# A conditioned two-block sequence kernel: value products in row groups, keys moved forward, and products of the identity in TensorE's waits

## The chip, the cores and the metric

The kernel runs on the 8 cores of one Trainium2 chip. Each core takes one eighth of the batch, and nothing is exchanged between cores. The metric is the device time in microseconds of the slowest core. An execution is profiled on every core; the profile page shows the slowest one.

## The reference

`x` is (128, 64, 256): 128 sequences of 64 tokens with 256 features, and `cond` is (128, 256). Two blocks follow each other.

```
# block 0, low-rank mixer, its factors computed from the condition
w  = gelu(layernorm(cond) @ W1 + b1) @ W2 + b2          # (B, 4 * 256 * 8)
a1, b1_, a2, b2_ = split(w, 4)                          # each (B, 256, 8)
y  = gelu(einsum(einsum(x, a1), b1_))
x  = x + einsum(einsum(y, a2), b2_)
# block 1, attention and MLP, both with RMS norm and FiLM
h  = rmsnorm(x) * norm1_w * (1 + scale1) + shift1       # scale, shift = cond @ film1_w + film1_b
P  = softmax((h Wq + bq)(h Wk + bk)^T / sqrt(256))
x  = x + (P (h Wv + bv)) Wproj + bproj
h  = rmsnorm(x) * norm2_w * (1 + scale2) + shift2
x  = x + gelu(h @ mlp_w1 + b) @ mlp_w2 + b
```

All of it is in 32-bit floating point.

## The kernel before

A core holds 16 sequences of 64 tokens as 4 chunks (`NCH`) of 256 tokens, features on the partitions. Each engine has one list of instructions written out by hand, in an order fixed at the end of its block, and semaphores tie the lists together. SyncE issues every load ahead of the work, in one queue: the head and the condition, the 16 pieces of `cond_w2` (0.5 MB each, with `x` after the fourth), `film0`, the fused weights' inputs `qk` and `vp`, then `mlp_w1`, `film1` and `mlp_w2`.

TensorE's list has four parts.

1. The mixer. `factor(m, k, odd)` multiplies one piece of `cond_w2` as it lands. Around these stand `a_transpose`, `to_rank`, `order_b` and `from_rank` for the two low-rank steps; each waits for ScalarE or VectorE to bring the product before it out of PSUM.
2. The first norm and FiLM. `film_products(0)`, `score_weights` (Wq Wk^T), `value_weights` (Wv Wproj), `mean_square(0, c)` and `bias_products` run while `film1` is still on its way. Then come `film_products(1)`, which waits for that transfer, `bias_transpose`, `mean_square(0, 1)` and `keys(0)`. `keys(c)` is h1 times the fused score weight; `values(c)` is h1 times the fused value weight. Both need `norm_film(0, c)` of VectorE, which needs `inv_rms(0, c)` of ScalarE, which needs `mean_square(0, c)`.
3. Attention by chunk: `score_products`, then `row_max` (VectorE), `exp_scores` (ScalarE), `normalize` (VectorE), `probs_transpose` (TensorE), `probs_evacuate` (ScalarE, L484), `attend` (TensorE, L990), `attended` (VectorE, L701: adds the attention's result to x). A chunk has 256 tokens in two tiles of 128 partitions (`TT`), and in each tile two sequences of 64. `pt_sb` holds each 128 x 128 block of transposed probabilities with zeros off the two 64 x 64 diagonal blocks; GpSimd clears it (L396), ScalarE writes the two diagonal blocks with one instruction each, and `attend(c)` is four products of 128 rows, 128 weight columns and 128 moving columns.
4. The MLP: `up(n)` and `down(n)`, 16 tiles of each. Its products are split into three (`three`, L800 to L802) and stand one behind another from `up(0)` to the end. `up(0)` needs `low_h2(1)` of VectorE.

A 32-bit product shows in the trace as two records on TensorE (PE) and two weight loads (PEld).

Of the kernel before, what the change touches and what calls it, by code (L numbers as in the profile page):

```python
# [27 lines left out]
P = 128  # L28
# [25 lines left out]
def build_program(nc):  # L54
# [17 lines left out]
    with ctx:  # L72
# [29 lines left out]
        pt_sb = [later(3, NCH * TT * (VC + T) + c * TT * P, TT, P) for c in range(NCH)]  # L102
# [88 lines left out]
        ps_c = [ctx.enter_context(nc.psum_tensor(f"ps_c{c}", [P, BANK], F32)) for c in range(NCH)]  # L191
# [17 lines left out]
        film_ps = [ps.rearrange("p (w k b) -> p w k b", w=2, k=KT) for ps in film_turned_ps]  # L209
        v_ps = [[ps_q[2 * (c % 2) + j][:, 0:VC] for j in range(TT)] for c in range(NCH)]  # L210
# [39 lines left out]
        pt_cleared = sem("pt_cleared")  # L250
# [114 lines left out]
        def _(pool):  # L365
# [18 lines left out]
            def gain(f, c):  # L384

                if f == 0:
                    pool.wait_ge(x1_done, c + 1)
                else:
                    pool.wait_ge(x2_done, KT * (c + 1))
# [4 lines left out]
            pool.wait_ge(factor_mm, 4)  # L394
            for c in range(NCH):
                pool.memset(pt_sb[c][:, :, :], 0.0).then_inc(pt_cleared, 1)  # L396
# [6 lines left out]
        def _(act):  # L403
# [37 lines left out]
            def square(n, c):  # L441
                if n == 0:
                    act.wait_ge(x1_done, c + 1)
                else:
                    act.wait_ge(x2_done, KT * (c + 1))
# [34 lines left out]
            def probs_evacuate(c):  # L480
                act.wait_ge(pt_turned, c + 1)
                act.wait_ge(pt_cleared, NCH)
                for w in SEQS:
                    act.activation(pt_sb[c][w, :, w], ps_c[c][w, 0:TT * T].rearrange("p (j q) -> p j q", j=TT),  # L484
                                   ACT.Copy).then_inc(pt_out, 1)
# [30 lines left out]
            g_evacuate()  # L516
            square(0, 1)
            inv_rms(0, 0)
# [55 lines left out]
        def _(dve):  # L574
# [120 lines left out]
            def attended(c):  # L695

                dve.wait_ge(att_mm, c + 1)
                dve.wait_ge(gain_done[0], c + 1)
                dve.wait_ge(sq_done[0], c + 1)
                for k in range(KT):  # L700
                    dve.scalar_tensor_tensor(x1[c][:, k, :], half(ps_c[c], k), att_bias[:, k:k + 1],  # L701
                                             x1[c][:, k, :], ALU.add, ALU.add).then_inc(x2_done, 1)
# [32 lines left out]
            mixed(3)  # L735
            square_sum(0, 1)
            bias_evacuate()
            norm_film(0, 0)
            film_evacuate(1)
            bias_vectors()  # L740
            square_sum(0, 2)
# [29 lines left out]
            low(1, 1)  # L771
            low_h2(1)
            attended(2)
            attended(3)
            square_sum(1, 2)
# [21 lines left out]
        def _(pe):  # L797
# [188 lines left out]
            def attend(c):  # L986
                pe.wait_ge(pt_out, len(SEQS) * (c + 1))
                for d in range(KT):
                    for j in range(TT):
# [175 lines left out]
```

## Time and profile before

| | us |
|---|---|
| median of 3 runs | 127.69 (127.67 to 127.78) |
| profiled execution, its own time | 128.06 |
| its slowest core, core 5, first to last instruction | 126.3 |
| its fastest core, core 2 | 121.7 |
| TensorE busy on core 5 | 109.0 (86%) |
| VectorE, ScalarE, GpSimd busy on core 5 | 57.3, 57.9, 11.9 |

The profiled execution spends 1.76 us outside the span of its slowest core, and its own time is 0.37 us above the median of the runs. TensorE has by far the most work, so what counts is where it waits and at which clock it runs. Two levels of the granted clock occur: 1.00 is 2.4 GHz, 0.50 is 1.2 GHz; a stretch between them has parts at both.

### The profile page before, as it was taken

How to read it: one execution, taken by the hardware profiler on the slowest of the kernel's cores; microseconds unless marked ns; L12 is line 12 of the kernel's file. 1: busy time of each engine (PE TensorE's matmuls, PEld its weight loads, DVE VectorE, ACT ScalarE, POOL GpSimd, SP SyncE). 2: the span in 40 equal slices, each digit the busy share in tenths (PEclk: the TensorE clock that was granted, in tenths of full speed). 3: DMA queues.
4: the chain of work that ended last, by engine and by line, in shares of the span. 5: the costliest groups of instructions: out<-in, count | busy, mean ns of one | idle time of the engine just before them, and what ended most of it. 6: DMA issues, size and time to landing. Idle time of an engine off the chain costs nothing.

```text
span 126.3 us, 1855 instructions; the slowest of 8 cores (121.7 to 126.3 us)
## 1 busy us (share of the span) xinstructions
PE 109.0 (86%) x686; PEld 77.6 (61%) x686; DVE 57.3 (45%) x135; ACT 57.9 (46%) x124; POOL 11.9 (9%) x26
## 2 busy tenths in 40 slices
PE   0498679789979949999999759999999999999990
PEld 0473133134427718877788448888888888888860
DVE  1620011000115855968657697193884328333452
ACT  4520000025613457597776878699994222223200
POOL 6000000000030940000007003300000000000000
PEclk9999999999999996899999995999999999999999
DMA  1898999999999940000000000000000004000004
GB/s 39 203 298 275 343 354 319 341 359 357 315 352 340 344 191 13 3 5 3 0 0 0 5 0 0 0 0 0 0 0 0 5 0 166 0 0 0 3 0 166
DMA packets 4088, 15.15 MB, mean 120 GB/s; under 512 B 472, under 2 KB 488, under 8 KB 3696
## 3 DMA queue, kind: packets, MB, share of 16 engines
q1 hardware_dynamic: 4080, 15.04, 36.0%
q8 instruction: 5, 0.08, 0.3%
q14 instruction: 3, 0.02, 0.1%
HBM read 13.99 MB, written 1.05 MB: 119 GB/s over the span
## 4 chain that ended last, share of the span: by engine, by line
PE 57%; DMA 30%; SPq 5%; DVE 4%; issue 1%; ACT 0%
DMA film_raw<-film 17%; DMA stream<-cond_w 13%; PE ps_c L949 7%; PE ps_q L801 6%; PE ps_q L800 6%; PE ps_q L802 6%; PE ps_q L965 6%; PE ps_c L802 6%; PE ps_c L801 6%; PE ps_c L800 6%; PE ps_c L990 3%; SPq L347 3%; PE ps_c L942 2%; PE ps_c L975 2%; DVE gz L720 1%
## 5 line engine op out<-in xcount | busy, mean ns | idle before, releaser
L503 ACT ACTIVATE x_sb<-ps_q,head_sb 128x512 f32<-128x512 f32 x16 | 11.1, 695 | 17.0 <-PE ps_q L802 17.0
L873 PE MATMUL ps_q<-stream,hid 128*32 128x256 f32 x128 | 13.9, 550 | 2.5 <-DMA stream<-cond_w 2.4
L800 PE MATMUL ps_q<-h_hi,w_hi 128*128 128x512 f32 x32 | 13.0, 407 | 0.0
L711 DVE TENSOR_TENSOR gelu_lo<-x_sb,gelu_hi 128x512 fp32r<-128x512 f32 x16 | 11.0, 691 | 4.3 <-ACT x_sb L503 3.1
L801 PE MATMUL ps_q<-h_hi,w_lo 128*128 128x512 f32 x32 | 12.7, 397 | 0.0
L802 PE MATMUL ps_q<-h_lo,w_hi 128*128 128x512 f32 x32 | 12.6, 393 | 0.0
L801 PE MATMUL ps_c<-gelu_hi,w_lo 128*128 128x512 f32 x32 | 12.5, 389 | 0.0
L802 PE MATMUL ps_c<-gelu_lo,w_hi 128*128 128x512 f32 x32 | 12.5, 389 | 0.0
L800 PE MATMUL ps_c<-gelu_hi,w_hi 128*128 128x512 f32 x32 | 12.4, 389 | 0.0
L392 POOL TENSOR_TENSOR stream<-stream,film_sb 128x512 f32<-128x512 f32 x8 | 8.7, 1103 | 33.5 <-DVE stream L701 30.2
L873 PEld LDWEIGHTS ps_q<-stream,hid 128*32 128x32 f32 x128 | 3.7, 135 | 10.8 <-DMA stream<-cond_w 6.9
L614 DVE COPY a_sb<-ps_c 128x256 f32<-128x256 f32 x2 | 0.8, 425 | 20.4 <-PE ps_c L886 20.4
L949 PE MATMUL ps_c<-stream,g_sb 128*128 128x256 f32 x32 | 9.1, 436 | 0.0
L965 PE MATMUL ps_q<-vp_sb,stream 128*128 128x257 f32 x32 | 7.8, 386 | 0.0
L949 PEld LDWEIGHTS ps_c<-stream,g_sb 128*128 128x128 f32 x32 | 6.7, 215 | 1.1
L708 DVE CAST gelu_hi<-x_sb 128x512 fp32r<-128x512 f32 x8 | 3.4, 426 | 8.8 <-ACT x_sb L503 8.8
L800 PEld LDWEIGHTS ps_q<-h_hi,w_hi 128*128 128x128 f32 x32 | 6.3, 196 | 1.3
L802 PEld LDWEIGHTS ps_q<-h_lo,w_hi 128*128 128x128 f32 x32 | 6.1, 192 | 1.3
L801 PEld LDWEIGHTS ps_q<-h_hi,w_lo 128*128 128x128 f32 x32 | 6.2, 192 | 1.2
L801 PEld LDWEIGHTS ps_c<-gelu_hi,w_lo 128*128 128x128 f32 x32 | 6.0, 188 | 1.3
L800 PEld LDWEIGHTS ps_c<-gelu_hi,w_hi 128*128 128x128 f32 x32 | 6.0, 188 | 1.3
L802 PEld LDWEIGHTS ps_c<-gelu_lo,w_hi 128*128 128x128 f32 x32 | 6.0, 188 | 1.2
(122 smaller groups left out, 172.1 us busy)
## 6 DMA issues: line engine op xcount, KB each, us to landing
stream<-cond_w SPq DMA_DIRECT2D x16, 512.0 KB, 17.1
stream<-mlp_w SPq DMA_DIRECT2D x2, 1024.0 KB, 22.2
x_sb<-x_t SPq DMA_DIRECT2D x1, 1024.0 KB, 13.1
film_raw<-film SPq DMA_DIRECT2D x2, 512.0 KB, 19.9
out_t<-gz SPq DMA_DIRECT2D x4, 256.0 KB, 2.1
qk_sb<-qk_t SPq DMA_DIRECT2D x1, 512.0 KB, 19.1
vp_in_sb<-v_t_proj SPq DMA_DIRECT2D x1, 512.0 KB, 19.3
head_sb<-cond_head SPq DMA_DIRECT2D x1, 306.0 KB, 3.3
```

Of the source, the lines that this page charges most:

```text
L347: sp.dma_start(w2c_sb(m)[:, k, odd], w2c_d[m, k, odd]).then_inc(w2c_in[m][k][odd], 16)
L392: pool.tensor_tensor(per_seq(to), per_seq(x1[c]), of_film(f, 0, c), ALU.mult).then_inc(gain_done[f], 1)
L503: act.activation(gelu_f[:, n % UR, :], u_slot[n % UR][:, :], ACT.Gelu, bias=cols["mlp_b1"][:, j:j + 1]).then_inc(gelu_done, 1)
L708: dve.tensor_copy(gelu_hi[:, n % UR, :], gelu_f[:, n % UR, :]).then_inc(gelu_hi_done, 1)
L711: dve.tensor_tensor(gelu_lo[:, n % UR, :], gelu_f[:, n % UR, :], f32(gelu_hi[:, n % UR, :]), ALU.subtract).then_inc(gelu_lo_done, 1)
L800: pe.matmul(outp, w_hi, r_hi, start=start, stop=False)
L801: pe.matmul(outp, w_lo, r_hi, start=False, stop=False)
L802: return pe.matmul(outp, w_hi, r_lo, start=False, stop=stop)
L873: last = pe.matmul(factor_ps[m][32 * g:32 * g + 32, :], hid[:, k, odd, :], w2c_sb(m)[:, k, odd, g, :], start=False, stop=ends)
L949: last = pe.matmul(half(ps_c[c], e), g_sb[:, k, e * P:(e + 1) * P], h1[c][:, k, :], start=(k == 0), stop=(k == KT - 1))
L965: last = pe.matmul(v_ps[c][j], h1[c][:, k, j * P:(j + 1) * P], vp_sb[:, k, :], start=(k == 0), stop=(k == KT - 1))
L990: last = pe.matmul(ps_c[c][:, d * C + j * P:d * C + (j + 1) * P], v_sb[c][:, j, d * P:(d + 1) * P], pt_sb[c][:, j, :], start=True, stop=True)
```

## The change

- `attend` works on a pair of chunks. For each chunk, feature half and token tile it issues two products of 64 rows, 128 weight columns and 64 moving columns, one for each sequence of the tile; one sequence lies in partitions 0 to 63 and the other in 64 to 127, so the two use different row groups of TensorE. They write to different PSUM banks of the pair. Nothing multiplies the zeros any more; `pt_sb` is half as wide and isn't cleared.
- `probs_evacuate` is one instruction for all 128 partitions instead of two for 64. `attended` waits for both chunks of the pair and is four instructions of 128 x 128 instead of two of 128 x 256.
- `mean_square(0, 0)` stands ahead of `value_weights`; `keys(0)`, `mean_square(0, 1)` and `bias_transpose` stand ahead of `film_products(1)`; `values(0)` ahead of `film_transpose(1)`. ScalarE and VectorE have `inv_rms(0, 0)` and `norm_film(0, 0)` earlier, and `film_evacuate(1)` and `low(1, 1)` later.
- `keep_busy(n)` issues n products of a 128 x 128 block of ones with the identity into a PSUM bank that nobody reads then. There are 13 up to `order_b(0)`, 8 from there to `order_b(1)`, 5 ahead of `probs_transpose(3)` and 1 ahead of the last `attend`.

```
-        pt_sb = [later(3, NCH * TT * (VC + T) + c * TT * P, TT, P) for c in range(NCH)]
+        pt_sb = [later(3, NCH * TT * (VC + T) + c * TT * T, TT, T) for c in range(NCH)]
...
-        ps_c = [ctx.enter_context(nc.psum_tensor(f"ps_c{c}", [P, BANK], F32)) for c in range(NCH)]
+        ps_chunks = ctx.enter_context(nc.psum_tensor("ps_c", [P, NCH, BANK], F32))
+        ps_c = [ps_chunks[:, c, :] for c in range(NCH)]
...
+        def attended_ps(c, k, j):
+            at = (c % PC) * C + k * P + j * T
+            return ps_chunks[:, PC * (c // PC):PC * (c // PC + 1), at:at + T]
...
-            pool.wait_ge(factor_mm, 4)
-            for c in range(NCH):
-                pool.memset(pt_sb[c][:, :, :], 0.0).then_inc(pt_cleared, 1)
...
             def probs_evacuate(c):
                 act.wait_ge(pt_turned, c + 1)
-                act.wait_ge(pt_cleared, NCH)
-                for w in SEQS:
-                    act.activation(pt_sb[c][w, :, w], ps_c[c][w, 0:TT * T].rearrange("p (j q) -> p j q", j=TT),
-                                   ACT.Copy).then_inc(pt_out, 1)
+                act.activation(flat(pt_sb[c]), ps_c[c][:, 0:TT * T], ACT.Copy).then_inc(pt_out, 1)
...
             g_evacuate()
+            inv_rms(0, 0)
             square(0, 1)
-            inv_rms(0, 0)
             vp_evacuate()
...
             def attended(c):
-                dve.wait_ge(att_mm, c + 1)
+                dve.wait_ge(att_mm, PC * (c // PC + 1))
                 dve.wait_ge(gain_done[0], c + 1)
                 dve.wait_ge(sq_done[0], c + 1)
                 for k in range(KT):
-                    dve.scalar_tensor_tensor(x1[c][:, k, :], half(ps_c[c], k), att_bias[:, k:k + 1],
-                                             x1[c][:, k, :], ALU.add, ALU.add).then_inc(x2_done, 1)
+                    for j in range(TT):
+                        x1_j = x1[c][:, k, j * P:(j + 1) * P].rearrange("p (w q) -> p w q", q=T)
+                        dve.scalar_tensor_tensor(x1_j, attended_ps(c, k, j), att_bias[:, k:k + 1], x1_j, ALU.add,
+                                                 ALU.add).then_inc(x2_done, 1)
...
             mixed(3)
+            norm_film(0, 0)
             square_sum(0, 1)
             bias_evacuate()
-            norm_film(0, 0)
+            square_sum(0, 2)
+            bias_vectors()
             film_evacuate(1)
-            bias_vectors()
-            square_sum(0, 2)
             low(0, 0)
...
             low_h2(0)
-            low(1, 1)
             low_h2(1)
             attended(2)
             attended(3)
+            low(1, 1)
             square_sum(1, 2)
...
-            def attend(c):
-                pe.wait_ge(pt_out, len(SEQS) * (c + 1))
-                for d in range(KT):
-                    for j in range(TT):
-                        last = pe.matmul(ps_c[c][:, d * C + j * P:d * C + (j + 1) * P], v_sb[c][:, j, d * P:(d + 1) * P],
-                                         pt_sb[c][:, j, :], start=True, stop=True)
-                last.then_inc(att_mm, 1)
+            def attend(p):
+                pe.wait_ge(pt_out, PC * (p + 1))
+                for i in range(PC):
+                    for d in range(KT):
+                        for j in range(TT):
+                            for n, w in enumerate(SEQS):
+                                c = PC * p + i
+                                at = i * C + d * P + j * T
+                                last = pe.matmul(ps_c[PC * p + n][:, at:at + T], v_sb[c][w, j, d * P:(d + 1) * P],
+                                                 pt_sb[c][w, j, :], start=True, stop=True)
+                    last.then_inc(att_mm, 1)
...
+            def keep_busy(n, ps=ps_q[0]):
+                for _ in range(n):
+                    pe.matmul(ps[:, 0:P], ones_f[:, :], ident[:, :], start=True, stop=True)
...
+            pe.wait_ge(const_done, 1)
+            keep_busy(2)
             a_transpose(0)
+            keep_busy(2)
             to_rank(0)
             factor_open(2)
             for k in range(KT):
                 for odd in range(2):
                     factor(1, k, odd)
+                    keep_busy(2)
             order_b(0)
+            keep_busy(1)
             factor(2, 0, 0)
             from_rank(0)
             factor(2, 0, 1)
+            keep_busy(2)
             factor(2, 1, 0)
             factor_open(3)
+            keep_busy(1)
             factor(2, 1, 1)
+            keep_busy(2)
             factor(3, 0, 0)
             a_transpose(1)
             factor(3, 0, 1)
             to_rank(1)
             factor(3, 1, 0)
+            keep_busy(1)
             factor(3, 1, 1)
+            keep_busy(2)
             order_b(1)
             film_products(0)
             from_rank(1)
             film_transpose(0)
             score_weights()
+            mean_square(0, 0)
             value_weights()
-            mean_square(0, 0)
             bias_products()
+            keys(0)
+            mean_square(0, 1)
+            bias_transpose()
             film_products(1)
-            bias_transpose()
-            mean_square(0, 1)
-            keys(0)
             mean_square(0, 2)
+            values(0)
             film_transpose(1)
-            values(0)
             keys(1)
...
             attend(0)
-            attend(1)
             keys(3)
             values(3)
             mean_square(1, 0)
             score_products(3)
             probs_transpose(2)
             mean_square(1, 1)
+            keep_busy(5)
             probs_transpose(3)
-            attend(2)
-            attend(3)
+            keep_busy(1)
+            attend(1)
             for n in range(0, 4):
                 up(n)
```

## Rows read from the trace of the kernel before

**Rows 1.** The cores: span, then mean granted clock.

```profile
core 3: 125.6 us, clock 0.959
...
core 5: 126.3 us, clock 0.973
```

**Rows 2.** Windows of core 5: length, busy time by engine, granted clock, DMA share, GB/s.

```profile
12.00:27.00 15.00, 11.30 (x76) 3.52 (x78) 0.85 (x2) 0.85 (x3) 0.00 (x0) 1.00 0.99 337
...
48.00:51.20 3.20, 3.20 (x10) 2.52 (x9) 1.85 (x5) 2.45 (x5) 0.00 (x0) 0.54 0.01 5
...
75.80:79.00 3.20, 2.98 (x11) 2.79 (x12) 2.37 (x6) 2.60 (x4) 1.04 (x1) 0.50 0.00 0
79.00:122.00 43.00, 43.00 (x191) 35.58 (x191) 21.42 (x37) 21.43 (x34) 1.04 (x1) 1.00 0.03 13
```

**Rows 3.** Core 5, chain that ended last: start, length, what.

```profile
47.39 0.31 PE ps_q L864 x2
47.71 0.46 PE ps_c L942 x2
48.17 3.19 PE ps_c L949 x8
51.36 0.65 PE ps_c L942 x2
...
53.86 1.73 PE ps_c L949 x8
```

**Rows 4.** Core 5, TensorE in order of time, first waits.

```profile
36.14 0.64 PE L873 MATMUL ps_q<-stream,hid 128*32 128x256 f32 x8 [0.43 <-DMA stream<-cond_w]
...
46.75 0.64 PE L929 MATMUL ps_c<-film_raw,head_sb 128*32 128x128 f32 x16 [1.85 <-DMA film_raw<-film]
```

**Rows 5.** Core 5, VectorE in order of time, end of `norm_film(0, 1)`.

```profile
51.01 0.69 DVE L658 TENSOR_TENSOR stream<-stream,film_sb 128x512 f32<-128x512 f32 x1
```

**Rows 6.** Core 3, a window, and a product of its TensorE in order of time.

```profile
37.00:43.00 6.00, 5.97 (x39) 3.84 (x40) 1.93 (x7) 1.01 (x2) 0.80 (x4) 0.50 0.98 342
...
49.52 1.96 PE L949 MATMUL ps_c<-stream,g_sb 128*128 128x256 f32 x8 [0.57 <-DVE stream L658]
```

**Rows 7.** Core 5, TensorE in order of time, attention and its end.

```profile
63.35 0.45 PE L983 MATMUL ps_c<-ident,stream 64*64 64x64 f32 x8
63.73 0.69 PE L975 MATMUL ps_c<-stream 128*64 128x64 f32 x16
64.35 2.05 PE L990 MATMUL ps_c<-stream 128*128 128x128 f32 x16
66.23 1.89 PE L949 MATMUL ps_c<-stream,g_sb 128*128 128x256 f32 x8
...
73.43 0.45 PE L983 MATMUL ps_c<-ident,stream 64*64 64x64 f32 x8 [1.51 <-DVE stream L692]
74.22 1.16 PE L990 MATMUL ps_c<-stream 128*128 128x128 f32 x8 [0.34 <-ACT stream L484]
76.02 2.07 PE L990 MATMUL ps_c<-stream 128*128 128x128 f32 x8 [0.64 <-ACT stream L484]
```

**Rows 8.** Core 5, ScalarE and VectorE ahead of the last value products.

```profile
75.40 0.57 ACT L484 ACTIVATE stream<-ps_c 64x128 f32<-64x128 f32 x2
...
65.54 1.77 DVE L701 SCALAR_TENSOR_TENSOR stream<-ps_c,att_bias,stream 128x256 f32<-128x256 f32 x4 [0.40 <-PE ps_c L990]
...
75.83 0.69 DVE L662 TENSOR_TENSOR h_lo<-stream,h_hi 128x512 fp32r<-128x512 f32 x1
```

**Rows 9.** Core 5, products in row groups of 32, and their weight loads.

```profile
38.49 1.15 PE L916 MATMUL ps_c<-y_sb,b_sb 32*128 32x256 f32 x16
39.56 0.33 PE L935 MATMUL ps_q<-ident,film_rows 128*128 128x128 f32 x1
...
38.48 0.74 PEld L916 LDWEIGHTS ps_c<-y_sb,b_sb 32*128 32x128 f32 x16 [0.20 <-ACT b_sb L435]
```

**Rows 10.** Core 0, a window of the late stage.

```profile
73.00:79.40 6.40, 6.16 (x19) 5.25 (x20) 2.40 (x6) 4.11 (x7) 2.09 (x2) 0.51 0.00 0
```

More of the change, by code:

```diff
@@ L249, in build_program @@
         fused_step = sem("fused_step")
-        pt_cleared = sem("pt_cleared")
         film_mm = [sem(f"film{f}_mm") for f in range(2)]
@@ L388, in gain @@
                 else:
-                    pool.wait_ge(x2_done, KT * (c + 1))
+                    pool.wait_ge(x2_done, KT * TT * (c + 1))
                 pool.wait_ge(film_done[f], 2 * KT)
@@ L444, in square @@
                 else:
-                    act.wait_ge(x2_done, KT * (c + 1))
+                    act.wait_ge(x2_done, KT * TT * (c + 1))
                 if c >= 2:
```

## The prediction

> **What bounds the kernel now.** I read the cores first. They end far apart, from 121.7 us on core 2 to 126.3 us on core 5, though their work is the same [rows 1]. So something outside the work differs, and the metric takes the worst. The windows of the granted clock come next. From 79 us to 122 us TensorE is busy without a break at 1.00; before that, two stretches of core 5 stand at about half, 48.0 to 51.2 us and 75.8 to 79.0 us [rows 2]. The reader is to see that both begin shortly after TensorE had waited. Ahead of the first it waited 1.85 us for `film1` [rows 4], ahead of the second 1.51, 0.34 and 0.64 us for the softmax and its evacuation [rows 7]. Other cores fall elsewhere: core 3 runs from 37 to 43 us at 0.50 [rows 6], core 0 from 73 to 79.4 us at 0.51 [rows 10]. Last I read TensorE in order of time for the end of each stage. Up to 36.14 us it waits for the last piece of `cond_w2` [rows 4]; from there on its own work and these waits set the end, so a microsecond saved on it is a microsecond of the span.
>
> **Step 1, keys moved ahead of film1.** On core 5 the 1.85 us wait [rows 4] is filled with `keys(0)` and what follows, provided that h1 of chunk 0 is ready then. With `mean_square(0, 0)` one product group earlier (1.73 us, the length of a group of this size [rows 3]) and `norm_film(0, 0)` ahead of two other VectorE instructions, it is. The wait held the clock down as well: `keys(0)` took 3.19 us in the low stretch against 1.73 us for `keys(1)`, and `mean_square(0, 2)` took 0.65 us against 0.46 us [rows 3]. That is 1.46 + 0.19 us. Together 3.5 us.
>
> What is late next is `keys(1)`. Its h1 is done at 51.70 us, 3.5 us after `mean_square(0, 1)` ended at 48.17 us [rows 3, 5]; that chain (norm on ScalarE, a weight split on both engines, then two VectorE instructions) keeps its order. In the new list TensorE has less between these two points: `bias_transpose` 0.31, `film_products(1)` 0.64, `mean_square` 0.46, `values(0)` 1.73, one small transpose of about 0.1, in all 3.2 us [rows 3, 4]. So a wait of 0.3 to 0.5 us appears ahead of `keys(1)`. I take 0.4, and step 1 gives 3.1 us on core 5. On core 3 film1 was no wait; there only the 0.57 us ahead of `keys(0)` [rows 6] goes, and 0.2 us are left.
>
> **Step 2, value products in row groups.** Before, a pair of chunks was 8 products, 16 records, 1.88 us from start to next start, 0.118 us a record [rows 7]. Now it is 16 products, 32 records. The trace has no product of 64 rows with 128 weight columns and 64 moving columns. Its neighbours are: 0.039 us a record for 64-column products in two column groups, 0.048 us for 64 x 64 x 64 (both [rows 7]), and 0.067 us for four row groups with 256 moving columns [rows 9]. Below, 32 x 0.039 is 1.25 us; above, if the two row groups didn't overlap at all, the old pace stays and it is 32 x 0.118 = 3.8 us. I take 0.050, nearest to the 64 x 64 x 64 row, since that has the same rows and moving columns: 1.6 us a pair, 0.3 us less than before.
>
> The row on loads is the one to weigh. 16 loads of 32 x 128 took 0.74 us, and so at most 0.046 us each [rows 9]. The Trainium skill (TensorE: Matmul & The Clock Gate, section LDWEIGHTS) says that a load takes the number of its columns divided by 1.2 GHz, however few its rows, which is 107 ns for 128 columns. By that, if loads went one after another, a pair would take 3.4 us instead of 1.6 us, and the whole forecast would be 3.6 us higher for both pairs. The trace doesn't bear this out for loads into different row groups.
>
> **Step 3, VectorE in attended.** Four instructions of 128 x 256 took 1.77 us [rows 8]. Eight of half the size are between 1.77 us (cost by elements) and twice that (cost by instruction); I take 2.2 us. They start only when the pair is done, some 0.8 us later for the first chunk. Behind them on VectorE are `square_sum(1, 0)`, `normalize(2)`, `square_sum(1, 1)` and then `row_max(3)`, which has to follow `score_products(3)` at once because the whole late chain hangs on it. The hiding work is `keys(3)`, `values(3)` and what TensorE does after 66.23 us [rows 7]. I count nothing, and 0.5 us as the upper bound if the cover runs out. The cleared buffers on GpSimd lay beside other work and give nothing.
>
> **Step 4, the late waits.** From `probs_transpose(3)` at 73.43 us the chain was: second evacuation of ScalarE ended at 75.97 us (two instructions, 0.57 us [rows 8]), last value products begun at 76.02 us and, with their share at the low clock, 2.07 us long [rows 7]; the next product (`up(0)`) starts behind them at 78.09 us. `up(0)` also needs `low_h2(1)`, which ended at 76.52 us [rows 8], so it isn't the limit. Now the evacuation is one instruction, 0.27 us shorter, so the pair starts 2.3 us after `probs_transpose(3)`; at 1.6 us it ends at 3.9 us, where it was 4.66. That is 0.75 us. If the clock also stays up, the first products of `up(0)` don't run at half speed: 78.09 to 79.0 us at 0.50 [rows 2] is 0.9 us, half of which, 0.5 us, comes back.
>
> The 5 idle products have 10 records. At the pace of a 128 x 128 x 128 product (0.118 us a record [rows 7]) they take 1.2 us, inside the wait of 1.51 us. At the low level 2.07 us for 8 records [rows 7] makes 2.6 us, which is 1.1 us too long; that is the price if the clock has fallen by then. The single one costs nothing ahead of a wait. About 1.6 us of waiting stay empty, between it and the evacuation, so I don't count on the clock holding on every core.
>
> **Step 5, the early idle products.** Up to `order_b(0)` there are 13: 3.1 us at 1.00, 6.7 us at the low level. TensorE idles 15.00 - 11.30 = 3.7 us from 12 to 27 us [rows 2], so at the high level they fit and at the low one they push the list by up to 3.0 us. The durations there show the low level for most of core 5 (though the column says 1.00), so the push is possible; but full-size products may bring the clock up earlier, and then the other work of the stage shrinks too. The 8 later ones take 1.9 us at 1.00. The end of this stage is set by the last piece of `cond_w2` at 36.14 us [rows 4]. I take 0. The other thing they may do is keep the stretch from 37 to 43 us of core 3 at 1.00, worth up to half of 6 us [rows 6].
>
> **The sum.** Core 5: 126.3 - 3.1 - 0.3 - 0.75 - 0.5 = 121.65 us. Core 3, if its early stretch stays low: 125.6 - 0.2 - 0.3 - 0.75 - 0.5 = 123.85 us. Eight cores draw the place of the low stretches, and the slowest counts. I expect one core to keep one such stretch, worth 1.5 us above core 5's clean sum (half of a 3.2 us stretch [rows 2]): 123.2 us. With 1.76 us outside the span and 0.37 us off for the median of the runs, 124.6 us.
>
> **The rivals.**
> The clock isn't held. Core 3's early stretch stays and the late one too. The late pair then runs at the low level, 3.2 us instead of 1.6, and 0.5 us of `up(0)` isn't regained: 123.85 + 2.1 = 125.95, with the same offsets 127.3 us. For it speaks the empty 1.6 us; against it, that waits shorten everywhere. Chance 0.15.
> Early products push the start, at the low level. 3.0 us late at `order_b(0)`, part of it caught up before 36.14 us; I leave 2.0 us: 126.6 us. For it: the last piece was already waited for only 0.43 us on core 5 [rows 4], so little slack is left behind the push. Chance 0.12.
> The weight loads bind, the one that ends slower. Both pairs go at 0.118 us a record: 64 x 0.068 = 4.4 us more, 129.0 us. It decides from 124.6 to 127.95, that is from 0.050 + 3.35 / 64 = 0.102 us a record. The 46 ns at most of a 32-row load speak against it [rows 9]. Chance 0.06.
> The change does nothing that can be measured: what step 1 saves returns as other waits on VectorE, between 127.4 and 127.95 us. Chance 0.04.
> All is recovered, on all cores: 121.65 + 1.4 = 123.0 us. That lies in my case, for which 0.63 is left, own range 122.6 to 126.0 us.
>
> **Range and chances.** 122.6 to 127.2 us leaves out the loads, part of the unheld clock and little below. A difference of 0.2% (0.26 us) is about what a measurement of this kernel can tell from none. Faster by more 0.87 (my case, most of the two next), within it 0.05, slower 0.08.
>
> **What the profile would show.** Step 1: no wait ahead of L929's second group, `keys(0)` at 1.7 us, a wait of 0.3 to 0.5 us ahead of `keys(1)`. Step 2: 32 records of the attend line in 1.3 to 2.1 us. Step 3: `row_max(3)` within 0.2 us of `score_products(3)`. Step 4: `probs_transpose(3)` not behind the idle products, no 0.50 after it, 3.9 us to `up(0)`. Step 5: the last `cond_w2` product still waiting for its transfer on every core. I am wrong if the low stretches only move, or if that last product starts late.

## The result, and the profile after

The changed kernel took 131.31 us (median of 4 runs, 130.35 to 142.0), the kernel before in the same session 127.73 us. The ratio is 1.0241, 95% interval 1.0162 to 1.0319: 2.4% slower, and clear of no change. The prediction was 124.6 us, with a range up to 127.2 us. Some executions, the 142.0 among them, ran with one die at a lower clock or more than 1.5% above the fastest of their kernel: they count in the medians but in no ratio, and where too few others were left there is no ratio.

The profiled execution took 131.61 us. These are its cores; those of the kernel before are in [rows 1].

```profile
core 0: 123.9 us, clock 1.000
...
core 2: 129.8 us, clock 0.969
...
core 7: 128.8 us, clock 0.956
```

Core 0 is the only one below its time of before (125.1 us), and the only one whose recorded clock never fell. To see where the time lies, each core's trace is cut at four instructions: **A** up to the end of the last product with `cond_w2`; **B** from there to the start of `keys(1)`; **C** to the start of `probs_transpose(3)`; **D** to the start of `up(0)`; **E** from there to the end. Means over the eight cores, in us, worked out from the rows of TensorE in order of time:

| | A | B | C | D | E | mean span | slowest |
|---|---|---|---|---|---|---|---|
| before | 36.05 | 15.39 | 19.73 | 4.30 | 48.67 | 124.14 | 126.3 |
| after | 37.77 | 15.27 | 19.95 | 5.10 | 49.77 | 127.86 | 129.8 |
| after, core 0 | 36.98 | 14.91 | 19.96 | 4.09 | 47.96 | 123.9 | |
| after, core 2 | 39.47 | 15.16 | 19.95 | 5.24 | 49.98 | 129.8 | |

The mean core lost 3.7 us: 1.7 in A, 0.1 back in B, 0.2 in C, and 1.9 in D and E together. The late stage of core 2, TensorE in order of time (start, length, line, out<-in, count, idle time before):

```profile
72.91 1.28 PE L1036 MATMUL ps_q<-ident,ones_f 128*128 128x128 f32 x10
74.58 0.45 PE L985 MATMUL ps_c<-ident,stream 64*64 64x64 f32 x8 [0.40 <-DVE stream L692]
74.96 0.49 PE L1036 MATMUL ps_q<-ident,ones_f 128*128 128x128 f32 x2
76.74 3.14 PE L997 MATMUL ps_c<-stream 64*128 64x64 f32 x32 [1.29 <-ACT stream L485]
79.82 0.79 PE L802 MATMUL ps_q<-h_hi,w_hi 128*128 128x512 f32 x1
80.41 0.63 PE L803 MATMUL ps_q<-h_hi,w_lo 128*128 128x512 f32 x1
```

and windows of the same core (columns as in [rows 2]):

```profile
72.90:76.70 3.80, 2.15 (x21) 1.69 (x19) 3.60 (x8) 2.90 (x11) 0.00 (x0) 1.00 0.00 0
76.70:83.40 6.70, 6.66 (x41) 5.77 (x42) 3.34 (x10) 2.93 (x5) 2.27 (x2) 0.55 0.01 2
```

The same on core 0:

```profile
71.85 0.45 PE L985 MATMUL ps_c<-ident,stream 64*64 64x64 f32 x8 [0.40 <-DVE stream L692]
72.23 0.49 PE L1036 MATMUL ps_q<-ident,ones_f 128*128 128x128 f32 x2
74.00 2.00 PE L997 MATMUL ps_c<-stream 64*128 64x64 f32 x32 [1.29 <-ACT stream L485]
75.94 0.50 PE L802 MATMUL ps_q<-h_hi,w_hi 128*128 128x512 f32 x1
76.27 0.39 PE L803 MATMUL ps_q<-h_hi,w_lo 128*128 128x512 f32 x1
```

Three things are to be seen against [rows 7]. Before, chunk 2's value products filled a part of the wait (0.34 us idle, 1.16 us work, 0.64 us idle). Now both chunks stand behind the last evacuation, and 1.29 us are empty in one piece. All 32 records follow the wait, where only 8 of 128 x 128 x 128 did: at full clock D is 4.09 us. And on core 2 TensorE then runs some 6.7 us at about half clock, where the low stretch of core 5 was 3.2 us [rows 2]: the pair takes 3.14 instead of 2.00 us and the up products 0.63 instead of 0.39 us each. Core 0 had the same waits and kept its clock. Stretches of that length did exist before ([rows 10], core 0). In the window from 66 to 90 us every core of before had a mean clock below 1.00, 0.93 on six cores and 0.86 on cores 0 and 6; now it is 0.86 on seven and 1.00 on core 0.

In B, TensorE of core 0:

```profile
45.82 1.96 PE L951 MATMUL ps_c<-stream,g_sb 128*128 128x256 f32 x8 [0.63 <-DVE stream L658]
...
51.89 1.97 PE L951 MATMUL ps_c<-stream,g_sb 128*128 128x256 f32 x8 [0.46 <-DVE stream L658]
```

The wait ahead of `film1` [rows 4] is gone, on all eight cores, but `keys(0)` waits 0.63 us (1.27 us on core 5) and `keys(1)` 0.46 us.

### The profile page after: what moved, and what is told of

The parts are those of the page before. It is cut to its first block, busy times and chain, and to the rows that moved or that the text cites. A ratio compares the mean times of both kernels' runs of the same rounds, so it can differ in the third digit from the quotient of the medians.

```text
span 129.8 us, 2023 instructions; the slowest of 8 cores (123.9 to 129.8 us)
## 1 busy us (share of the span) xinstructions
PE 113.3 (87%) x772; PEld 83.6 (64%) x772; DVE 59.1 (46%) x143; ACT 56.7 (44%) x120; POOL 12.0 (9%) x22
## 4 chain that ended last, share of the span: by engine, by line
PE 55%; DMA 15%; SPq 15%; DVE 9%; issue 3%; ACT 1%; DVEq 0%
DMA film_raw<-film 15%; SPq L353 14%; PE ps_q L802 6%; PE ps_q L803 6%; PE ps_q L804 6%; PE ps_c L951 6%; PE ps_c L803 5%; PE ps_c L802 5%; PE ps_c L804 5%; PE ps_q L967 4%; PE ps_c L997 4%; DVE stream L658 3%; DVE stream L655 2%; PE ps_c L977 2%; PE ps_c L944 2%
## 5 line engine op out<-in xcount | busy, mean ns | idle before, releaser
L875 PE MATMUL ps_q<-stream,hid 128*32 128x256 f32 x128 | 12.0, 452 | 5.4 <-DMA stream<-cond_w 5.1
L398 POOL TENSOR_TENSOR stream<-stream,film_sb 128x512 f32<-128x512 f32 x8 | 9.8, 1247 | 70.9 <-DVE film_sb L635 41.3
L802 PE MATMUL ps_q<-h_hi,w_hi 128*128 128x512 f32 x32 | 13.7, 429 | 0.0
L804 PE MATMUL ps_q<-h_lo,w_hi 128*128 128x512 f32 x32 | 13.2, 412 | 0.0
L1036 PEld LDWEIGHTS ps_q<-ident,ones_f 128*128 128x128 f32 x54 | 8.0, 208 | 4.6 <-issue 4.4
L1036 PE MATMUL ps_q<-ident,ones_f 128*128 128x128 f32 x54 | 10.2, 313 | 0.0
L875 PEld LDWEIGHTS ps_q<-stream,hid 128*32 128x32 f32 x128 | 2.7, 116 | 10.9 <-DMA stream<-cond_w 10.3
L951 PE MATMUL ps_c<-stream,g_sb 128*128 128x256 f32 x32 | 7.9, 390 | 1.1 <-DVE stream L658 1.1
L499 ACT ACTIVATE gelu_hi<-ps_q,head_sb 128x512 fp32r<-128x512 f32 x8 | 5.5, 689 | 4.9 <-PE ps_q L804 4.7
L951 PEld LDWEIGHTS ps_c<-stream,g_sb 128*128 128x128 f32 x32 | 5.7, 189 | 2.6 <-issue 1.9
## 6 DMA issues: line engine op xcount, KB each, us to landing
vp_in_sb<-v_t_proj SPq DMA_DIRECT2D x1, 512.0 KB, 20.1
```

The costliest lines, as they stand in the source:

```text
L398: pool.tensor_tensor(per_seq(to), per_seq(x1[c]), of_film(f, 0, c), ALU.mult).then_inc(gain_done[f], 1)
L499: act.activation(gelu_hi[:, n % UR, :], u_slot[n % UR][:, :], ACT.Gelu, bias=cols["mlp_b1"][:, j:j + 1]).then_inc(gelu_hi_done, 1)
L802: pe.matmul(outp, w_hi, r_hi, start=start, stop=False)
L804: return pe.matmul(outp, w_hi, r_lo, start=False, stop=stop)
L875: last = pe.matmul(factor_ps[m][32 * g:32 * g + 32, :], hid[:, k, odd, :], w2c_sb(m)[:, k, odd, g, :], start=False, stop=ends)
L951: last = pe.matmul(half(ps_c[c], e), g_sb[:, k, e * P:(e + 1) * P], h1[c][:, k, :], start=(k == 0), stop=(k == KT - 1))
```

## The experiments

There were eighteen runs of sixteen kernels, in five sessions, each beside the kernel before (medians 128.55, 128.13, 127.81, 127.90 and 127.25 us). A to E are means over the cores of the profiled execution; the ratio is to the kernel before, with its 95% interval.

| session, kernel | median us | ratio | A | B | C | D | E |
|---|---|---|---|---|---|---|---|
| 1 no_idle | 131.51 | | 36.56 | 15.25 | 19.95 | 5.75 | 50.76 |
| 1 no_early | 129.69 | 1.013 (1.003 to 1.024) | 36.33 | 14.91 | 19.95 | 5.32 | 50.25 |
| 1 only_early | 128.75 | | 36.59 | 14.55 | 19.73 | 4.02 | 48.79 |
| 1 only_late | 127.69 | 0.989 (0.949 to 1.029) | 36.47 | 15.01 | 19.73 | 3.50 | 48.56 |
| 2 old_attend | 126.69 | 0.979 (0.972 to 0.987) | 37.25 | 14.93 | 19.81 | 3.50 | 47.99 |
| 2 old_order | 130.04 | 1.021 (1.013 to 1.029) | 37.20 | 14.45 | 19.88 | 4.30 | 49.36 |
| 2 only_rows | 131.20 | 1.012 (1.004 to 1.020) | 36.80 | 14.47 | 19.88 | 5.77 | 49.91 |
| 2 only_keys | 130.64 | 1.014 (1.007 to 1.021) | 37.09 | 15.22 | 19.81 | 4.23 | 48.49 |
| 3 fill_wait | 127.63 | 1.001 (0.996 to 1.006) | 37.10 | 15.12 | 19.95 | 4.09 | 48.03 |
| 3 split_rows | 127.84 | | 37.10 | 15.22 | 19.96 | 3.23 | 48.16 |
| 3 idle_only | 126.09 | 0.986 (0.982 to 0.990) | 37.23 | 14.37 | 19.73 | 3.50 | 48.03 |
| 4 gain_waits | 125.58 | 0.988 (0.982 to 0.994) | 36.96 | 14.31 | 19.81 | 3.50 | 48.01 |
| 4 early_double | 129.00 | 1.016 (1.011 to 1.022) | 38.37 | 14.64 | 19.73 | 4.14 | 48.40 |
| 4 split_best | 125.94 | 0.991 (0.986 to 0.995) | 37.39 | 14.82 | 19.87 | 3.22 | 48.00 |
| 4 idle_only_2 | 125.93 | 0.991 (0.987 to 0.996) | 37.32 | 15.00 | 19.73 | 3.50 | 47.98 |
| 5 gain_no_early | 124.91 | 0.987 (0.980 to 0.994) | 36.32 | 14.33 | 19.81 | 3.50 | 48.00 |
| 5 gain_waits_2 | 125.27 | 0.990 (0.986 to 0.994) | 37.33 | 14.43 | 19.81 | 3.50 | 48.00 |

half_moving took 129.18 us in its profiled execution and has no ratio.

### Are the idle products to blame?

First the idle products alone, taken out or put in. no_idle leaves out all of them, no_early the 21 up to `order_b(1)`; only_early and only_late put one of the two groups into the kernel before.

```
-            keep_busy(5)      # no_idle: these, and all the early ones too
...
-            keep_busy(1)
```

> The changed kernel without any idle product. Theory L (the loss sits at the late value products, whose clock falls to 0.50 for about 7 us on most cores, idle products or not): the low stretch stays on all cores, post-load part about 90 us, and only the late start of the mixer's end goes, so 129.5 to 130.5 us. Theory E (the early idle products push the loads' use and the start by 1.5 us): 129.5 us or below, with the last product of cond_w2 back at 36.5 us at most on every core. Rival H (the idle products hold the clock where they can): without them more cores fall, 131.5 us or more.

> The changed kernel without the 21 early idle products; the 6 late ones stay. Theory E: the last product of cond_w2 starts 1 to 1.5 us earlier in the mean of the cores and the time falls by as much, to 129.5 to 130 us. Rival N (the later landing in the changed kernel is spread of the memory between executions, not the idle products): no change, 130.5 to 131.5 us, and the last product stays at 37 us in the mean.

> The kernel before with only the 21 early idle products. Theory E: last product of cond_w2 at 37 us in the mean instead of 35.7, 129 us. Rival N: 127.7 us. Rival H (they hold the clock from 15 to 43 us): stretches at 0.50 ahead of 45 us vanish on cores 3 and 7 and the time falls by 1 us to 126.7.

> The kernel before with only the 6 late idle products. [...] Rival (the idle products themselves move the fall to a worse place): low stretches of about 7 us on most cores, 129 us or more.

Without any idle product D and E together are larger by another 1.6 us (5.75 and 50.76; only_rows below, also without them, has 0.8 us), so the late ones helped in the changed kernel too. In the kernel before the late ones did just what they are for: D was 3.50 us on all eight cores, against 4.30 us. Dropping the early ones left D and E at 5.32 and 50.25 us. So the idle products were not what made the kernel slow late; for A the four kernels left it open.

### Which of the other two parts?

The late idle products stay, and one part at a time goes back (old_attend: value products, evacuation and `attended` as before; old_order: the lists around `film1` as before), or one part stands alone in the kernel before.

```
-            attend(1)          # old_attend
+            attend(2)
+            attend(3)
...
-            keys(0)            # old_order: back behind film_products(1)
```

> The changed kernel with the value products, their clearing, evacuation and additions as before. Theory L: the late low stretch is at most 3.4 us on nearly all cores, 2 us or more come back: 128 to 129 us. Rival (the row groups are innocent, the loss is early and in the keys' order): 130.5 us or more.

> The changed kernel with the old order of keys, film1 and norm on all three engines. Theory K (the new order gains nothing since VectorE's norm_film(0, 0) collides with GpSimd's gain and takes 1.4 instead of 0.7 us, and keys(1) waits 0.46 us): within 0.7 us of the changed kernel. Rival (the new order hides film1 and is worth 1 us or more): 132 us or more.

> The kernel before with only the row groups. Theory L: the pair takes 1.93 us at the high clock and 3.1 to 3.9 at the low one, low stretches of about 7 us late on most cores, 129 to 130 us. Rival (row groups cost nothing by themselves): 127.0 to 128.0 us.

> The kernel before with only the keys moved ahead. Theory K: 127.0 to 128.0 us, the wait for film1 replaced by two waits of 0.4 to 0.6 us for VectorE. Rival (as I predicted): 125.5 us or less, since no stretch at 0.50 starts near 48 us on the slowest core.

This named the part that costs. With the old value products and everything else changed, the kernel is 2.1% faster than before, more than was expected, and the clock stands at 0.997 to 1.000 on every core. With row groups alone it is 1.2% slower, and D is 5.76 or 5.77 us on all eight cores. The order around `film1` made no difference to speak of (1.021 without it, 1.024 with it). Alone it cost 1.4%, which neither side of its expectation had, and why is open: against the trace of before its B is 0.2 us shorter and its D and E 0.3 us, while A, which the new order doesn't touch, is 1.0 us longer. (`low(1, 1)` of VectorE stands later in every kernel with row groups and goes back with them; it wasn't tried alone.) The late stage of core 4 of old_attend, TensorE in order of time:

```profile
72.61 0.45 PE L990 MATMUL ps_c<-ident,stream 64*64 64x64 f32 x8 [0.40 <-DVE stream L699]
72.98 0.49 PE L1036 MATMUL ps_q<-ident,ones_f 128*128 128x128 f32 x2
73.39 1.16 PE L997 MATMUL ps_c<-stream 128*128 128x128 f32 x8
75.19 1.16 PE L997 MATMUL ps_c<-stream 128*128 128x128 f32 x8 [0.64 <-ACT stream L491]
76.11 0.48 PE L807 MATMUL ps_q<-h_hi,w_hi 128*128 128x512 f32 x1
```

and of core 3 of only_rows, which has no idle product:

```profile
72.02 0.45 PE L985 MATMUL ps_c<-ident,stream 64*64 64x64 f32 x8 [1.51 <-DVE stream L692]
74.18 3.68 PE L997 MATMUL ps_c<-stream 64*128 64x64 f32 x32 [1.71 <-ACT stream L485]
77.79 0.79 PE L802 MATMUL ps_q<-h_hi,w_hi 128*128 128x512 f32 x1
```

In the first the last evacuation is followed by 1.16 us of work, in the second by 3.68 us.

### The empty wait, the binding into pairs, and the price of a record

Undoing the row groups changes the records, the binding of two chunks and the wait together. Four kernels part them. fill_wait fills the empty wait of the changed kernel. split_rows keeps the row groups but frees chunk 2's products, which then go into another PSUM tile as soon as their own evacuation is done. half_moving halves the moving columns of the value products; it leaves out half of the queries' results. idle_only is the kernel before with all idle products.

```
-            keep_busy(1)                       # fill_wait
+            keep_busy(6)
...
+            attend(1, [0])                     # split_rows
             keep_busy(1)
-            attend(1)
+            attend(1, [1])
...
-                pt_sb[c][w, j, :], ...         # half_moving
+                pt_sb[c][w, j, 0:T // 2], ...
```

> The changed kernel with 6 instead of 1 idle products ahead of the last value products, which fills the empty wait of 1.3 us there with 1.2 us of work. Theory W (the empty wait lets the clock fall): the clock stays at 1.00 late on all cores, up(0) starts 4.1 us after probs_transpose(3), 127 to 128.5 us. Rival R (the row-group products themselves count for too little, wait or not): low stretches of about 7 us stay on most cores, 130 us or more.

> The changed kernel with the last pair split: chunk 2's row-group products write to two free banks of the MLP and run ahead of the wait, only chunk 3's behind it. Theory P (binding the chunks in pairs is what makes the late chain longer): up(0) starts 3.1 to 3.3 us after probs_transpose(3) at the high clock, where it is 4.1 in the changed kernel and 3.5 with the old products, and fewer cores have a low stretch, 127.5 to 129 us. Rival R: the record of row groups at 1.00 is there, but the clock falls as before, 5 us or more to up(0) on most cores, 130 us or more.

> The kernel before with all 27 idle products and nothing else. If the three parts add up (row groups +2.5, keys +0.5, idle products -1 to -1.5 us in the mean span of the cores): mean span 123.0 to 123.5 us, up(0) 3.5 us after probs_transpose(3) on every core, ratio 0.98 to 0.99. Rival (the idle products only help together with the keys' order, since the wait for film1 is empty in the old one): low stretches from 46 us on some cores, ratio 0.99 to 1.01.

> The changed kernel with value products of 32 instead of 64 moving columns; half of the queries' results are left out. It is for the price of a record. If the weight loads bind (128 columns each, one after another), a pair of 32 records stays at 1.93 us at the high clock, 0.060 us a record. If the moving columns bind without overlap of the two row groups, it falls to about half, 1.0 us.

fill_wait, core 0, TensorE in order of time:

```profile
71.57 0.45 PE L985 MATMUL ps_c<-ident,stream 64*64 64x64 f32 x8 [0.40 <-DVE stream L692]
71.95 1.60 PE L1036 MATMUL ps_q<-ident,ones_f 128*128 128x128 f32 x12
73.73 2.00 PE L997 MATMUL ps_c<-stream 64*128 64x64 f32 x32 [0.17 <-ACT stream L485]
75.66 0.50 PE L802 MATMUL ps_q<-h_hi,w_hi 128*128 128x512 f32 x1
```

With ten more records in the wait the mean granted clock is 1.000 on all eight cores; the slowest reads

```profile
core 3: 126.1 us, clock 1.000
```

(This column says little of the first 20 us: there 8 records of a `cond_w2` product take 1.08 us at times and 0.64 us later, under the same 1.00.) Over all ten executions of fill_wait 5 of 80 cores have a mean clock under 0.99; in those of the changed kernel other than the 142.0 it is 27 of 32. D became 4.09 us everywhere and E 48.03 us. The kernel went from 1.024 to 1.001. So the low stretch hung on the empty 1.29 us, though core 0 shows that they don't bring it each time, and that stretch cost the mean core 5.10 + 49.77 - 4.09 - 48.03 = 2.75 us. What stays, 4.09 against the 3.50 us of idle_only, is the binding of the chunks and the price of the records. split_rows separates these two, core 0:

```profile
71.11 0.45 PE L988 MATMUL ps_c<-ident,stream 64*64 64x64 f32 x8 [0.40 <-DVE stream L695]
71.59 1.11 PE L1001 MATMUL ps_q<-stream 64*128 64x64 f32 x16
72.63 0.49 PE L1042 MATMUL ps_q<-ident,ones_f 128*128 128x128 f32 x2
73.26 1.11 PE L1001 MATMUL ps_c<-stream 64*128 64x64 f32 x16
```

With 16 records behind the last evacuation D is 3.19 or 3.20 us on seven cores, 0.9 us less than bound in pairs and 0.3 us less than the old products. Row groups alone were thus no loss; binding the two chunks was. In the time of the whole kernel the 0.3 us can't be seen: split_best below stands at 0.991, idle_only at 0.986 and 0.991.

half_moving tells what a record costs. Its first pair on core 0, TensorE and its weight loads, and the next products:

```profile
62.00 1.98 PE L997 MATMUL ps_c<-stream 64*128 64x32 f32 x32
63.91 1.99 PE L951 MATMUL ps_c<-stream,g_sb 128*128 128x256 f32 x8
...
62.00 1.86 PEld L997 LDWEIGHTS ps_c<-stream 64*128 64x128 f32 x32
```

and in the changed kernel itself, core 0:

```profile
62.62 2.00 PE L997 MATMUL ps_c<-stream 64*128 64x64 f32 x32
64.55 1.99 PE L951 MATMUL ps_c<-stream,g_sb 128*128 128x256 f32 x8
...
62.00 0.55 PEld L977 LDWEIGHTS ps_c<-stream 128*64 128x64 f32 x16
62.62 1.86 PEld L997 LDWEIGHTS ps_c<-stream 64*128 64x128 f32 x32
```

From start to next start the pair takes 1.91 us with 32 moving columns and 1.93 us with 64: 0.060 us a record either way. What is the same in both is the row of the loads, 32 in 1.86 us, at most 58 ns each. So the moving side doesn't set the pace, and neither does a fixed time for each record: the score products go at 0.039 us a record [rows 7]. What fits is that the loads of 128 columns do, one behind the other even when they go to different row groups. That is argued, not shown: no kernel had value products with fewer weight columns, and the 128-column loads of [rows 9], into row groups of 32, took at most 46 ns. The Trainium skill (TensorE: Matmul & The Clock Gate, section LDWEIGHTS) says that a load's time goes by its columns and not by its rows. In kind the trace agrees: 16 loads of 128 rows and 64 columns took 0.55 us, at most 34 ns each, less than the 58 ns of 64 rows and 128 columns. Its figure, columns divided by 1.2 GHz or 107 ns, is nearly twice the 58 ns measured here at a granted clock of 1.00, and the measurement decides.

### The order around film1, and the early idle products

In the changed kernel GpSimd's four gain products run at the same time as `norm_film(0, 0)`. gain_waits (the old value products, the new order, all idle products) holds the second to fourth gain back until that norm is done. early_double has 42 early idle products instead of 21, on the kernel before with the late ones left out. split_best is split_rows with the old order and 2 idle products in the wait, idle_only_2 repeats idle_only.

```
+                if (f, c) == (0, 1):           # gain_waits, in gain()
+                    pool.wait_ge(h_done[0], 1)
...
-            keep_busy(2)                       # early_double, each early call
+            keep_busy(4)
...
+            attend(1, [0])                     # split_best
+            keep_busy(2)
+            attend(1, [1])
```

> The changed kernel with the old value products (as in old_attend), and GpSimd's second to fourth gain held until norm_film(0, 0) is done. Theory K (GpSimd's gain and VectorE's norm_film(0, 0) slow each other): the second instruction of norm_film(0, 0) takes 0.7 instead of 1.42 us, the 0.63 us wait ahead of keys(0) goes, and keys(0) starts 8.2 us after the last cond_w2 product instead of 8.84; but keys(1) still hangs on the norm chain behind mean_square(0, 1), so its start gains at most 0.6 us, 14.3 us. Rival: both take the same time apart, 8.84 and 14.91 stay.

> The kernel before with 42 instead of 21 early idle products, nothing else. Theory E (they push the stage): last cond_w2 product ends at 38 us or later in the mean of the cores, mostly without a wait for its transfer. Rival N (spread of the loads): 36.5 to 37.2 us as in the kernels with 21, with the wait for its transfer merely shorter.

> All idle products (2 instead of 1 ahead of the last value products), the old keys' order, row groups with the last pair split. By the account: keys(1) 14.3 us after the last cond_w2 product, up(0) 3.2 to 3.3 us after probs_transpose(3), all clocks at 1.00, mean span 0.15 us below idle_only, ratio to before 0.98 to 0.99. Rival (row groups let the clock fall even without an empty wait): low stretches late on two cores or more, ratio 0.99 to 1.0.

> The kernel before with all 27 idle products again, beside split_best on the same chip: ratio 0.983 to 0.990 as the first time, for the comparison of the two.

VectorE and GpSimd of the changed kernel, core 0, in order of time:

```profile
43.53 0.69 DVE L655 TENSOR_TENSOR stream<-stream,rstd 128x512 f32<-128x512 f32 x1
44.26 1.42 DVE L658 TENSOR_TENSOR stream<-stream,film_sb 128x512 f32<-128x512 f32 x1
45.60 1.26 DVE L649 TENSOR_TENSOR row<-sq 128x256 f32<-128x256 f32 x1
...
41.44 5.14 POOL L398 TENSOR_TENSOR stream<-stream,film_sb 128x512 f32<-128x512 f32 x4 [38.51 <-DVE film_sb L635]
```

and of gain_waits, core 0:

```profile
42.48 0.69 DVE L664 TENSOR_TENSOR stream<-stream,rstd 128x512 f32<-128x512 f32 x1
43.21 0.69 DVE L667 TENSOR_TENSOR stream<-stream,film_sb 128x512 f32<-128x512 f32 x1
43.82 0.42 DVE L658 TENSOR_TENSOR row<-sq 128x256 f32<-128x256 f32 x1
...
44.07 3.25 POOL L401 TENSOR_TENSOR stream<-stream,film_sb 128x512 f32<-128x512 f32 x3 [2.50 <-DVE stream L667]
```

The same instruction is 0.69 us alone and 1.42 us beside GpSimd, the small sum 0.42 and 1.26 us. With GpSimd held back the wait ahead of `keys(0)` is gone and B is 14.24 us on seven cores, against 14.91 us on the undisturbed cores of the changed kernel and 14.32 us in the old order. The Trainium skill (GPSIMD Engine Reference, section 1, Specifications) says that GpSimd shares its SBUF interfaces with VectorE and contends with VectorE instructions that read two SBUF inputs. The rows agree in kind, but how much is lost varies. The product with `rstd` kept its 0.69 us here beside GpSimd, and took 0.97 us in the kernel before, where it also began beside GpSimd (core 0):

```profile
44.94 0.97 DVE L655 TENSOR_TENSOR stream<-stream,rstd 128x512 f32<-128x512 f32 x1
...
41.01 4.36 POOL L392 TENSOR_TENSOR stream<-stream,film_sb 128x512 f32<-128x512 f32 x4 [3.29 <-DVE film_sb L635]
```

early_double shows what idle products can cost. On core 0 the last `cond_w2` product, at 38.94 us, follows without a wait:

```profile
38.94 0.64 PE L880 MATMUL ps_q<-stream,hid 128*32 128x256 f32 x8
39.50 1.16 PE L1036 MATMUL ps_q<-ident,ones_f 128*128 128x128 f32 x8
```

So it is on all eight cores, and A is 38.37 us: with 42 of them TensorE's own list sets the end of the stage. With 21 that product still waits for its transfer on six to eight cores of a kernel.

idle_only and its repeat also tell what the wait ahead of `film1` was worth. This product group of idle_only, core 0, and then of idle_only_2, core 5, with `keys(0)` behind it:

```profile
46.19 0.64 PE L936 MATMUL ps_c<-film_raw,head_sb 128*32 128x128 f32 x16 [0.90 <-DMA film_raw<-film]
```

```profile
47.46 0.65 PE L936 MATMUL ps_c<-film_raw,head_sb 128*32 128x128 f32 x16 [1.79 <-DMA film_raw<-film]
...
48.73 3.57 PE L956 MATMUL ps_c<-stream,g_sb 128*128 128x256 f32 x8
```

All eight cores of idle_only waited there, 0.42 to 1.50 us, and B was still 14.32 us on seven of them: `keys(0)` and `keys(1)` were not ready any sooner. Only on core 5 of idle_only_2 did B reach 16.93 us, and there the clock fell; core 6, with the same wait (1.80 us) and a full clock, has 15.13 us. On these cores the wait itself is thus worth up to 0.8 us, the fall that can follow it 1.8 us.

Last, the best of B without the early products, beside a repeat.

```
-            keep_busy(2)                       # gain_no_early: every early call
```

> gain_waits without the 21 early idle products. Theory E (they push the stage by 0.6 us in the mean and their hold on the clock is worth little): last cond_w2 product back at 36.5 us in the mean, mean span 122.1 to 122.5 us, median 0.3 to 0.6 us below gain_waits_2. Rival H (they hold the clock from 37 us on): one or two cores have a stretch at 0.50 between 36 and 46 us, the slowest core is 1 to 3 us behind the mean, median 0.5 us or more above gain_waits_2.

> gain_waits again, beside gain_no_early on the same chip: ratio to the kernel before 0.980 to 0.992, all clocks at 1.00 from 37 us on, mean span 122.7 us.

A is 36.32 without and 37.33 us with them, but the times overlap: 124.91 and 125.27 us, intervals 0.980 to 0.994 and 0.986 to 0.994.

## Why the prediction was wrong

By its own steps, the forecast for core 5 against core 2 as measured (worked out from [rows 1, 3, 4, 7] and the tables above): A 36.8 against 39.5 us; B 13.8 against 15.2; C 19.4 against 19.95; D 3.6 against 5.2; E 48.05 against 50.0. Together 121.65 against 129.8 us; of the 8.1 us between them 1.5 us had been set aside for one low stretch.

**Step 4 failed, and is the main cause.** The step said that the pair starts 2.3 us after `probs_transpose(3)` and ends at 3.9 us, 0.75 us less than before, and that the clock gives 0.5 us back. At full clock the start came slightly earlier (2.15 us) and the end was 4.15 us. But it compared with a core at half clock. It also took the end of the old products, 78.09 us, for the start of `up(0)`, which began before that, 4.32 us after `probs_transpose(3)` and not 4.66 us; so its own numbers give 0.4 us and not 0.75 us. Before, core 5:

```profile
77.75 0.77 PE L800 MATMUL ps_q<-h_hi,w_hi 128*128 128x512 f32 x1
```

At equal clock the old value products with the idle products have their `up(0)` at 3.50 us and the changed ones at 4.09 us: a loss of 0.6 us, shown by idle_only and fill_wait. What was missed is that binding chunk 2 to chunk 3 takes 1.16 us of work out of the wait and sets it behind it. That also made the wait one empty piece. The step saw an empty wait ("about 1.6 us of waiting stay empty", measured 1.29 us), drew the right doubt, and then gave the unheld clock a chance of 0.15 and a price of 2.1 us on one core. It fell on seven of eight cores, for some 6.7 us on core 2 and not 3.2 us, and cost the mean core 2.75 us, where the kernel before lost 4.30 + 48.67 - 3.50 - 48.03 = 1.44 us to its own low stretches. 0.6 + 2.75 - 1.44 is the 1.9 us that D and E grew by. Every core of before had fallen too, most for half as long, which the forecast read from cores 5 and 0 alone. Undoing this one step is worth most: with the wait filled the kernel stands at 1.001, with the old value products at 0.979.

**Step 2 failed in its size.** The term of 0.050 us a record measured 0.060, a pair 1.93 us instead of 1.6 and slightly over the 1.88 us of before: 0.33 us a pair. The row of 32-row loads, at most 0.046 us each, was taken to speak against loads that go one after another, and 128-column loads in two row groups took up to 58 ns each. The rival "the weight loads bind" named what fits best with double its price; at 0.060 it is 0.6 us for both pairs and not 4.4 us.

**Step 1 failed by half.** Named rightly: the wait ahead of `film1` was filled on all cores, and the new wait ahead of `keys(1)` was forecast at 0.3 to 0.5 and measured 0.46 us. Missed were two things. The 1.85 us of core 5 were booked as if all of them moved `keys(1)`; idle_only shows that such a wait mostly lies beside a chain that holds `keys(1)` anyway, so most of the gain exists only on a core where the clock falls after it. And `norm_film(0, 0)`, put earlier, lands beside GpSimd's gains, which doubles one of its instructions and makes a 0.63 us wait ahead of `keys(0)`: an undisturbed core pays 0.6 us for the new order (14.91 against 14.32 us). The mean of B went down by 0.1 us only.

**Step 3 held.** `row_max(3)` was not held up: C grew by 0.22 us, 0.15 of it by the row groups (only_rows against before) and 0.08 by the order (only_keys). Its eight instructions took 2.16 us, where 2.2 was forecast.

**Step 5 failed in part.** The last `cond_w2` product still waited for its transfer, but on seven cores and not on every one; on core 7 TensorE's own list was late. And it stood later: the mean of A over the twelve traces with 21 early products is 37.2 us (36.6 to 37.8), over the seven without 36.5 us (36.1 to 37.1). So about 0.7 us of the 1.7 us go with them; the rest is not explained and may be spread of the transfers. Core 2, with the latest A, was late before its first idle product: its first `cond_w2` product started at 12.57 us after a wait,

```profile
12.57 2.31 PE L875 MATMUL ps_q<-stream,hid 128*32 128x256 f32 x16 [2.48 <-DMA stream<-cond_w]
```

Whether 21 idle products delay the transfers, by holding back the buffers that these refill, is argued and not shown. They do bring the fast pace earlier: on core 5 of before a piece of `cond_w2` still took 1.08 us at 26.8 us, on core 5 of fill_wait 0.64 us from 20.1 us on. That doesn't help A where its end waits for a transfer. What they give back, a clock that holds from 37 us on ([rows 6] shows a stretch of before without it), about pays for it: gain_no_early and gain_waits_2 can't be told apart.

**Still open:** why core 0 kept its clock with the same two waits; how much of A is the early products'; and which of old_attend, idle_only, gain_waits and gain_no_early is best, all 0.979 to 0.991. Each beats both kernels, and so does split_best (0.991), which has row groups. What all of them share is that chunk 2's value products run inside the late wait and that idle products fill more of it.

## What to carry to other kernels

Before two pieces of work are bound to one wait, ask what of them runs inside that wait today: here 1.16 us of useful work was moved behind it. Where the clock hangs on a wait, fill the wait to its end, or count the fall on every core, since the metric takes the slowest; and compare both kernels at the same clock, or a bad stretch of before is booked as a gain. An instruction moved earlier on VectorE is to be priced with what GpSimd does at that time.

## What the runs showed of the hardware

A wait of 1.29 us, on an engine busy before and after, was followed on core 2 by some 6.7 us at 0.55 of the clock, and by a fall on seven of eight cores; core 0 had the same wait and no fall. With ten more records of 128 x 128 x 128 in the wait no core of the profiled execution fell. Weight loads of 64 rows and 128 columns, alternating between two row groups, took at most 58 ns each at granted clock 1.00, and a record of their products 0.060 us; half the moving columns changed nothing. Beside a running GpSimd product a VectorE instruction of 128 x 512 went from 0.69 to 1.42 us and one of 128 x 256 from 0.42 to 1.26 us, while the product with `rstd` took 0.69 us in one kernel and 0.97 us in another.
